# One set of stationary columns that carries values and ones: softmax-weighted values and softmax sums from the same matmuls, with a new order of two interleaved streams

## The diff under test

The stationary operand of an attention unit is 32 columns wide for each of the 16 heads. Before, 16 of them held the head's values and 16 held zeros, two heads accumulated into one strip of 32 output rows, and a second set of matmuls with ones gave the sums. Now the other 16 columns hold ones, every head has its own output of 32 rows (16 of weighted values, 16 of the sum), even heads in the left half of the bank and odd heads in the right half, and `sums` with its bank use is gone. What follows is longer: ScalarE copies the odd heads' sums and values out, each under a mask of rows (`odd_parts`), VectorE adds the even heads' parts to both and inverts the sums (`recips`), swaps the two halves of each 32 rows so that sums stand where values stand (`turn_sums`), and GpSimd multiplies (`divide_out`) in place of VectorE's `scale_out`. The order of the calls in all four engine lists and the table of PSUM banks are new.

```diff
-            def sums(i, u, mode):
-                free("sm", u, mode)
-                pe.wait_ge(S["ex"], at("ex", i, 4 * u + 4))
-                strips(bank("sm", u), lambda h: ones[:, h % 2].rearrange("p q d -> p (q d)"), u).then_inc(S["sm"], 1)
...
             def weigh(i, u, mode):
...
-                strips(bank("pv", u), lambda h: v[:, b, h, :], u).then_inc(S["pv"], 1)
+                for p in range(2):
+                    for t in range(T1):
+                        for s in range(4):
+                            m = nc.tensor.matmul(heads("pv", u)[STRIP * s:STRIP * s + STRIP, 2 * p + t, :],
+                                                 v[:, b, 8 * t + 2 * s + p, :], pts[:, s, 2 * t + p, :], start=True, stop=True)
+                m.then_inc(S["pv"], 1)
...
+            def odd_parts(i, u):
+                act.wait_ge(S["pv"], at("pv", i, u + 1))
+                if u >= 2:
+                    act.wait_ge(S["pr"], at("pr", i, u - 1))
+                nc.scalar.activation(sumT[:, u % 2], bank("pv", u)[:, D:2 * D], ACT.Copy, scale=halves[:, 0:1]) \
+                    .then_inc(S["odd"], 1)
+                nc.scalar.activation(outT[:, u % 2], bank("pv", u)[:, D:2 * D], ACT.Copy, scale=halves[:, 1:2]) \
+                    .then_inc(S["odd"], 1)
...
             def recips(i, u):
-                dve.wait_ge(S["sm"], at("sm", i, u + 1))
-                if u >= 2:
-                    dve.wait_ge(S["pr"], at("pr", i, u - 1))
-                nc.vector.reciprocal(recT[:, u % 2], bank("sm", u)[:, 0:D]).then_inc(S["iv"], 1)
-
-            def scale_out(i, u):
-                dve.wait_ge(S["pv"], at("pv", i, u + 1))
+                dve.wait_ge(S["odd"], at("odd", i, 2 * u + 2))
+                nc.vector.scalar_tensor_tensor(out=sumT[:, u % 2], in0=bank("pv", u)[:, 0:D], scalar=halves[:, 1:2],
+                                               in1=sumT[:, u % 2], op0=ALU.mult, op1=ALU.add).then_inc(S["merged"], 1)
+                nc.vector.scalar_tensor_tensor(out=outT[:, u % 2], in0=bank("pv", u)[:, 0:D], scalar=halves[:, 0:1],
+                                               in1=outT[:, u % 2], op0=ALU.mult, op1=ALU.add).then_inc(S["merged"], 1)
+                dve.wait_ge(S["merged"], at("merged", i, 2 * u + 1))
+                nc.vector.reciprocal(sumT[:, u % 2], sumT[:, u % 2]).then_inc(S["iv"], 1)
+
+            def turn_sums(i, u):
                 dve.wait_ge(S["iv"], at("iv", i, u + 1))
-                nc.vector.tensor_tensor(recT[:, u % 2], bank("pv", u)[:, 0:D], recT[:, u % 2], ALU.mult) \
-                    .then_inc(S["mu"], 1)
+                nc.vector.memset(wait_pad[:, 2:3], 0.0)
+                nc.vector.stream_shuffle(sumT[:, u % 2], sumT[:, u % 2], list(range(16, 32)) + list(range(16))) \
+                    .then_inc(S["turned"], 1)
...
+            def divide_out(i, u):
+                pool.wait_ge(S["turned"], at("turned", i, u + 1))
+                nc.gpsimd.tensor_tensor(outT[:, u % 2], outT[:, u % 2], sumT[:, u % 2], ALU.mult).then_inc(S["mu"], 1)
...
-            nc.vector.memset(v1[:], 0.0)
-            nc.vector.memset(v2[:], 0.0)
+            nc.vector.memset(v1[:], 1.0)
+            nc.vector.memset(v2[:], 1.0)
```

More of the change, by code:

```diff
@@ L208, in decoder_kernel @@
             v2 = sb("v2", [P, PAIR, H, STRIP], stack=stack)
-            recT = sb("recT", [P, 2, D], stack=stack)
+            outT = sb("outT", [P, 2, D], stack=stack)
+            sumT = sb("sumT", [P, 2, D], stack=stack)
             k1 = sb("k1", [P, 2, T1, TOK], stack=stack)
@@ L229, in use @@
             USES.append((bank_no, sem, k, stream))
[L231 to L236, removed]
+        use("k2", 0, 6, "k2_done", 1, "B")
+        use("v2", 0, 7, "v2_done", 1, "B")
+        use("cT", 0, 4, "c_lo", 2, "A")
+        use("xT", 0, 0, "hT", 1, "B")
+        use("xT", 1, 3, "hT", 2, "B")
@@ L237, in decoder_kernel @@
         use("k1", 0, 5, "k1_done", 1, "B")
-        use("k1", 1, 3, "k1_done", 2, "B")
-        use("v1", 0, 4, "v1_done", 1, "B")
+        use("q1", 0, 2, "q_split", 1, "B")
+        use("q1", 1, 3, "q_split", 2, "B")
+        use("k0", 0, 6, "k0_done", 1, "A")
         use("s", 0, 0, "nmax", 1, "B")
-        use("s", 1, 5, "nmax", 2, "B")
+        use("s", 1, 1, "nmax", 2, "B")
         use("s", 2, 2, "nmax", 3, "B")
-        use("s", 3, 6, "nmax", 4, "B")
-        use("k0", 0, 3, "k0_done", 1, "A")
@@ L245, in decoder_kernel @@
-        use("q1", 1, 1, "q_split", 2, "B")
+        use("s", 3, 4, "nmax", 4, "B")
+        use("k1", 1, 5, "k1_done", 2, "B")
+        use("v0", 0, 6, "v0_done", 1, "A")
+        use("x0T", 0, 0, "x0_lo", 1, "A")
         use("k0", 1, 7, "k0_done", 2, "A")
[L247 to L252, removed]
@@ new lines, in decoder_kernel @@
+        use("v1", 0, 5, "v1_done", 1, "B")
+        use("s", 4, 2, "nmax", 5, "B")
+        use("s", 5, 4, "nmax", 6, "B")
+        use("s", 6, 6, "nmax", 7, "B")
+        use("s", 7, 3, "nmax", 8, "B")
+        use("sT", 0, 7, "ex", 1, "B")
+        use("sT", 1, 0, "ex", 2, "B")
+        use("sT", 2, 5, "ex", 3, "B")
+        use("sT", 3, 1, "ex", 4, "B")
+        use("v1", 1, 2, "v1_done", 2, "B")
+        use("q0", 0, 6, "q0_done", 1, "A")
+        use("mT", 1, 0, "aug", 2, "B")
+        use("pv", 0, 3, "merged", 2, "B")
@@ L266, in decoder_kernel @@
+        use("q0", 1, 5, "q0_done", 2, "A")
+        use("sT", 4, 1, "ex", 5, "B")
+        use("sT", 5, 4, "ex", 6, "B")
         use("sT", 6, 6, "ex", 7, "B")
-        use("sT", 7, 4, "ex", 8, "B")
-        use("s0", 0, 5, "exp0", 1, "A")
+        use("sT", 7, 0, "ex", 8, "B")
+        use("s0", 0, 7, "exp0", 1, "A")
         use("s0", 1, 2, "exp0", 2, "A")
-        use("pr", 0, 3, "res", 1, "B")
-        use("s0", 2, 0, "exp0", 3, "A")
-        use("s0", 3, 1, "exp0", 4, "A")
-        use("k0", 2, 7, "k0_done", 3, "A")
@@ L274, in decoder_kernel @@
[L274 to L279, removed]
-        use("pt0", 0, 6, "pts0", 1, "A")
-        use("pr", 1, 5, "res", 2, "B")
+        use("s0", 2, 1, "exp0", 3, "A")
+        use("s0", 3, 5, "exp0", 4, "A")
+        use("q0", 2, 4, "q0_done", 3, "A")
+        use("pr", 0, 0, "res", 1, "B")
+        use("pv", 1, 3, "merged", 4, "B")
@@ L282, in decoder_kernel @@
+        use("k0", 2, 7, "k0_done", 3, "A")
+        use("q0", 3, 2, "q0_done", 4, "A")
+        use("k0", 3, 0, "k0_done", 4, "A")
+        use("xT", 2, 4, "hT", 3, "B")
+        use("pt0", 0, 6, "pts0", 1, "A")
+        use("v0", 1, 1, "v0_done", 2, "A")
+        use("q2", 0, 3, "q_split", 3, "B")
+        use("pr", 1, 4, "res", 2, "B")
+        use("s0", 4, 2, "exp0", 5, "A")
+        use("s0", 5, 6, "exp0", 6, "A")
         use("pt0", 1, 4, "pts0", 2, "A")
-        use("s", 8, 3, "nmax", 9, "B")
@@ L284, in decoder_kernel @@
-        use("s", 9, 2, "nmax", 10, "B")
-        use("s", 10, 7, "nmax", 11, "B")
-        use("s", 11, 6, "nmax", 12, "B")
+        use("s", 8, 7, "nmax", 9, "B")
+        use("s", 9, 3, "nmax", 10, "B")
+        use("s", 10, 1, "nmax", 11, "B")
+        use("s", 11, 0, "nmax", 12, "B")
         use("pv0", 0, 5, "ol0", 1, "A")
[L288 to L292, removed]
@@ L331, in decoder_kernel @@
[L331 to L339, removed]
+        use("xT", 3, 4, "hT", 4, "B")
+        use("pt0", 2, 7, "pts0", 3, "A")
+        use("q2", 1, 2, "q_split", 4, "B")
+        use("pv0", 1, 1, "ol0", 2, "A")
@@ new lines, in decoder_kernel @@
+        use("mT", 2, 0, "aug", 3, "B")
+        use("s", 12, 5, "nmax", 13, "B")
+        use("s", 13, 6, "nmax", 14, "B")
+        use("s", 14, 7, "nmax", 15, "B")
+        use("s", 15, 3, "nmax", 16, "B")
+        use("sT", 8, 4, "ex", 9, "B")
+        use("sT", 9, 1, "ex", 10, "B")
+        use("sT", 10, 0, "ex", 11, "B")
+        use("sT", 11, 2, "ex", 12, "B")
+        use("w0", 0, 5, "res0", 2, "A")
+        use("pt0", 3, 6, "pts0", 4, "A")
+        use("mT", 3, 7, "aug", 4, "B")
+        use("pv0", 2, 0, "ol0", 3, "A")
@@ new lines, in decoder_kernel @@
+        use("pv", 2, 3, "merged", 6, "B")
+        use("sT", 12, 2, "ex", 13, "B")
+        use("sT", 13, 7, "ex", 14, "B")
+        use("sT", 14, 1, "ex", 15, "B")
+        use("sT", 15, 6, "ex", 16, "B")
+        use("v0", 2, 4, "v0_done", 3, "A")
+        use("pv0", 3, 0, "ol0", 4, "A")
+        use("s0", 6, 7, "exp0", 7, "A")
+        use("s0", 7, 2, "exp0", 8, "A")
+        use("pv", 3, 1, "merged", 8, "B")
+        use("pt0", 4, 3, "pts0", 5, "A")
+        use("pt0", 5, 0, "pts0", 6, "A")
@@ new lines, in decoder_kernel @@
+        use("pr", 2, 6, "res", 3, "B")
+        use("pv0", 4, 4, "ol0", 5, "A")
+        use("v0", 3, 0, "v0_done", 4, "A")
+        use("pr", 3, 3, "res", 4, "B")
+        use("pt0", 6, 7, "pts0", 7, "A")
+        use("pv0", 5, 0, "ol0", 6, "A")
+        use("pt0", 7, 6, "pts0", 8, "A")
+        use("pv0", 6, 1, "ol0", 7, "A")
+        use("xT", 4, 7, "h3_lo", 1, "B")
+        use("pv0", 7, 6, "ol0", 8, "A")
+        use("xT", 5, 4, "h3_lo", 2, "B")
```

(212 more changed lines are left out.)

132 lines of the change are left out of this document (14 added, 118 removed).

## The program it belongs to

```python
# layer 1, HD = 256 // 16 = 16
h = _layernorm(x, ln1_w, ln1_b)
q, k, v = ...            # h @ qkv_w + qkv_b, split in 16 heads of 16
attn = jnp.einsum('bhtd,bhsd->bhts', q, k) * scale
attn = jnp.where(causal[None, None], neg, attn)
attn = jnp.where(tgt_mask[:, None, None, :], neg, attn)
attn = jax.nn.softmax(attn, axis=-1)
sa = jnp.einsum('bhts,bhsd->bhtd', attn, v)
x = x + sa.transpose(0, 2, 1, 3).reshape(B, T, C) @ proj_w + proj_b
h = _layernorm(x, ln2_w, ln2_b)
...                      # q from h, k and v from enc; enc_mask; softmax
x = x + ca @ out_w + out_b
h = _layernorm(x, ln3_w, ln3_b)
h = jax.nn.gelu(h @ mlp1_w + mlp1_b, approximate=False)
x = x + h @ mlp2_w + mlp2_b
```

## Where the time went without the edit

| what | value |
|---|---|
| median of 3 runs | 1453.59 us (1450.67 to 1454.27) |
| profiled execution: its own time | 1454.04 us |
| profiled execution: span in the profile | 1452.3 us |
| mean granted TensorE clock | 0.989 of full speed |
| TensorE matmul (PE) busy | 1346.7 us, 93% of the span |
| TensorE weight load (PEld) busy | 1198.7 us, 83% |
| VectorE (DVE) busy | 1008.5 us, 69% |
| ScalarE (ACT) busy | 766.1 us, 53% |
| GpSimd (POOL) busy | 312.7 us, 22% |
| share of the chain that ended last | PE 89%, of it line 1475 (sums and weighted values) 9% |

### One profiled run, no edit

One profiled execution on the slowest core, in us unless ns is written; L12 is line 12 of the kernel. 1 busy time (PEld: TensorE's weight loads), 2 busy tenths in 40 slices (PEclk: granted clock), 3 DMA queues, 4 the chain that ended last, 5 costly groups with the idle time before them and its releaser, 6 DMA issues.

```text
span 1452.3 us, 46703 instructions
## 1 busy us (share of the span) xinstructions
PE 1346.7 (93%) x18091; PEld 1198.7 (83%) x18107; DVE 1008.5 (69%) x2435; ACT 766.1 (53%) x1786; POOL 312.7 (22%) x426
## 2 busy tenths in 40 slices
PE   2689999999999999999999999999999999999966
PEld 1568898888889888888888888888888888888856
DVE  4436867676776868677686767768686777867664
ACT  3055556555564655556465555645565555546412
POOL 3021312212221221122122122212212221312200
PEclk9999999999999999999999999999999999999988
DMA  7100000000100000010000000010000001000000
GB/s 226 38 16 18 2 25 3 9 19 2 26 2 25 3 9 19 2 26 2 25 3 9 19 6 22 2 26 2 16 12 9 19 2 26 2 11 2 9 3 8
DMA packets 41686, 25.50 MB, mean 18 GB/s; under 512 B 24188, under 2 KB 40096, under 8 KB 41504
## 3 DMA queue, kind: packets, MB, share of 16 engines
q1 hardware_dynamic: 40896, 22.04, 5.6%
q0 software_dynamic: 608, 0.54, 0.1%
HBM read 18.38 MB, written 4.19 MB: 16 GB/s over the span
## 4 chain that ended last, share of the span: by engine, by line
PE 89%; issue 3%; ACT 3%; DVE 2%; POOL 1%; DMA 1%; SPq 0%; POOLq 0%; ACTq 0%; DVEq 0%
PE bank L1238 26%; PE bank L1475 9%; PE bank L1258 7%; PE bank L1378 6%; PE bank L1265 6%; PE bank L1318 5%; PE bank L1338 5%; PE bank L1465 5%; PE bank L1500 4%; PE bank L1437 4%; PE bank L1327 4%; PE bank L1401 2%; PE bank L1429 2%; PE bank L1679 1%; PE bank L1371 1%
## 5 line engine op out<-in xcount | busy, mean ns | idle before, releaser
L669 ACT ACTIVATE pts<-bank,key_add 128x512 f32<-128x512 f32 x256 | 156.8, 688 | 126.3 <-PE bank L1465 125.0
L522 POOL TENSOR_TENSOR rstd_t<-vare,minus_half 128x1 f32<-128x1 f32 x96 | 54.4, 566 | 733.8 <-DVE vare L804 733.6
L516 POOL TENSOR_TENSOR probs<-probs,rec 128x512 f32<-128x512 f32 x128 | 135.7, 1060 | 269.8 <-DVE rec L840 268.2
L907 DVE TENSOR_REDUCE nmax_t<-bank 128x4 f32<-128x512 f32 x256 | 163.0, 685 | 30.6 <-PE bank L1437 30.6
L624 ACT ACTIVATE probs<-bank,nmax_t 128x128 f32<-128x128 f32 x512 | 144.5, 383 | 17.6 <-DVE nmax_t L833 16.1
L632 ACT ACTIVATE pts_t<-bank 128x512 f32<-128x512 f32 x128 | 76.6, 598 | 111.6 <-PE bank L1327 111.6
L833 DVE TENSOR_REDUCE nmax_t<-bank 128x4 f32<-128x512 f32 x128 | 86.4, 687 | 56.2 <-PE bank L1318 56.2
L925 DVE RECIPROCAL recT<-bank 128x256 f32<-128x256 f32 x64 | 112.3, 1754 | 16.9 <-PE bank L1475 16.9
L898 DVE TENSOR_SCALAR q<-bank,halves_q,half_bias 128x128 f32<-128x128 f32 x256 | 87.4, 404 | 26.9 <-PE bank L1378 25.2
L838 DVE TENSOR_REDUCE sum<-probs 128x4 f32<-128x512 f32 x128 | 85.3, 666 | 14.0 <-ACT probs L624 13.7
L1318 PE MATMUL bank<-k,q 64*128 64x128 f32 x1024 | 74.1, 284 | 17.2 <-ACT pts L669 14.9
(11 more groups left out here) (207 smaller groups left out, 3972.2 us busy)
## 6 DMA issues: line engine op xcount, KB each, us to landing
x_in<-in_x_dram SPq DMA_DIRECT2D x16, 256.0 KB, 3.0
out_dram<-xres SPq DMA_DIRECT2D x32, 128.0 KB, 2.4
c_in<-in_ctx_dram SPq DMA_DIRECT2D x16, 192.0 KB, 3.3
stage<-in_L_xattn_mlp_w_dram SPq DMA_DIRECT2D x2, 1024.0 KB, 6.8
c_in<-in_ctx_dram SPq DMA_DIRECT2D x16, 64.0 KB, 2.2
stage<-in_L_xattn_Wq_dram SPq DMA_DIRECT2D x1, 1024.0 KB, 10.5
stage<-in_L_xattn_Wo_dram SPq DMA_DIRECT2D x8, 128.0 KB, 9.7
m_in<-in_mask_BxS_bf_dram SPq DMA_DIRECT2D x64, 16.0 KB, 5.9
```

The lines of the kernel that those rows point to most:

```text
L516: nc.gpsimd.tensor_tensor(probs0[:, g % 3], probs0[:, g % 3], rec0[:, g % 4, :].unsqueeze(2).to_broadcast([P, 4, T]), ALU.mult) \
L669: nc.scalar.activation(pts[:, s].rearrange("p h q -> p (h q)"), bank("sT", 4 * u + s)[:], ACT.Exp, bias=key_add[:, u // 2, u % 2:u % 2 + 1 ...
L907: nc.vector.tensor_reduce(nmax_t[:, :, s, :, 0], bank("s", 4 * u + s)[:].rearrange("p (t r k) -> p t r k", t=T1, r=2), AX, ALU.max, negate ...
```

## Forecast, written ahead of the run

The prediction took TensorE to bound the kernel: 1453.6 us, less 60 us for the removed matmuls, plus 8 us of new waits, gives 1402 us, with 1385 to 1425 us in 8 of 10 cases.

## Timing with the edit

Change in run time: -0.81%.

The changed kernel takes 1442.25 us (median; 1436.12 to 1447.05) against 1454.14 us before: a ratio of 0.9919, with a 95% interval of 0.9898 to 0.994. It is faster by about 12 us, or 0.8%; 52 us had been forecast. If a change counts as faster only from 2% on, this is "the same", to which the prediction gave a chance of 0.03.

What follows compares the result with a forecast made beforehand.

Steps and rivals of the forecast that it cites:

- TensorE bounds the kernel, and all that it no longer does comes off the time.: Steady turns: TensorE's matmuls are busy 85.4 to 86.3 of 88 us, so work removed there shortens the time in full.
- 64 units save 60 us, new waits give back about 8 us.: Attention units: dropping one of two matmul sets saves about 0.94 us each, 60 us in all; new waits cost 8 us.
- the 8 us of new waits: TensorE behind the longer chain: about 0.5 us per turn of new waits, some 8 us in all.
- the forecast for a steady turn: Steady turns: 3.3 us less per turn than before.
- The longer chain from the weighted values to the projection is hidden by the matmuls between them.: Between `weigh` and `attended`: about 4.4 us of chain and some hops, mostly hidden by 5 to 7 us of other matmuls.
- The 0.42 us that the prediction gives for the shuffle: VectorE, per unit: the new shuffle was put at the 0.42 us of the multiply that leaves VectorE.
- VectorE is fuller and works in order, and the chains stay open: VectorE's queue: 1.6 us of each of 64 chains stays open on TensorE, adding 102 us, to 1495 us; slower had 0.06.
- the forecast 67: VectorE in a turn: busy for some 67 of 82 us, not yet the bound.

## Review

### Why the prediction was too low, and where the expected gain went

The main cause, first: in the new order TensorE ran out of instructions in 14 of 15 steady turns, in the middle of the layer-0 scores; in the fifteenth no masks were loaded at that time. The block of its program that it needed about 26 us into a turn came late because of the mask loads for the next turn, 1024 packets of 1 or 128 bytes in about 10 us. With nothing changed but the start of these loads, the same kernel took 1407.35 us instead of 1442.25 us, and the kernel before took the same time as ever (ratio 0.9993, 0.9976 to 1.0011). So 35 of the 40 us by which the forecast of 1402 us (1385 to 1425 us) was missed are these stops and what they drew after them.

- "TensorE bounds the kernel, and all that it no longer does comes off the time." Right in the main. With the 16 matmuls of the sums in each unit replaced by one short matmul in the old order, the kernel took 1404.86 us: 47 us of a worked-out 53 us came off. (A turn, put at about 85 us, took 83.75 us; the sum doesn't use it.)
- "64 units save 60 us, new waits give back about 8 us." The second term is the step that failed: the 8 us of new waits, 0.5 us in a turn. It took the durations of the engines and what stands between the weighted values and the projection, and it took for granted that TensorE's own program is always there. In its place the runs showed 35 us that the mask loads cost. The stops alone are 24.8 us of idle time in 14 turns; four stretches of 3.4 us at half clock behind them lost about 7 us more, by estimate; and about 3 us are smaller waits that went with them, as TensorE's idle time fell by 27.9 us over the 15 turns when the loads were moved. What the supply of instructions does could not be read from the rows of busy time; the line of the instruction queue and the idle time "issue" are where it shows.
- Without the stops the forecast for a steady turn held: 3.3 us less had been expected, and with the later mask loads a turn fell from 83.75 to 80.28 us, by 3.5 us.
- "The longer chain from the weighted values to the projection is hidden by the matmuls between them." Right for the steady turns. The chain was sized at 4.4 us and has 4.8 us of work (0.48 + 0.47 on ScalarE, 0.48 + 0.47 + 1.74 + 0.44 on VectorE, 0.73 on GpSimd), and TensorE's matmuls wait there for nothing from 400 to 1000 us. Leaving out the reciprocal, 1.7 us of each chain, left a steady turn at 80.2 us. The 0.42 us that the prediction gives for the shuffle stands in none of the rows that it names; the multiply that it means takes 0.425 us in the trace of the kernel before.
- The ends were not counted, and they are the other 5 us. The last turn has layer 1 alone, its chains stand open (TensorE waits 8.5 us before the projections, where it waited 1.6 us before the change), and it takes 84.8 us instead of 81.4 us, though the removed matmuls alone had brought it to 74.8 us; leaving out the reciprocal took 5 us off it. Before the first full turn 1.6 us were added, which wasn't followed up. These ends are why even the kernel with the later mask loads stands at 1407 us.
- "VectorE is fuller and works in order, and the chains stay open" was the way to the other side, at 1495 us. VectorE is busy for about 66 us of a turn, near the forecast 67, and the chains stay open in the last turn alone. TensorE's 0.8 us before the scores of the second attention, which end with VectorE, are new, but the reciprocal isn't their cause; what is wasn't tried.

The Trainium skill, page "Runtime: NRT & Kernel Launch", section "Instruction fetch mechanics", says that instructions are streamed in blocks of 16 KiB over a DMA queue of the sequencer's own, and that the crossing of a block is mostly hidden. The trace agrees on the block (158 instruction packets, 2.59 MB) and on most of the crossings: 9 to 11 packets go in a full turn. One crossing a turn wasn't hidden in the changed kernel: 14 stops of 0.3 to 3.4 us.

Not settled: whether the packets of one byte or those of 128 bytes hold the instruction packet up, where on the way they meet, and why in the old order one packet left in the middle of the loads (20.6 to 22.3 us into a turn, with the loads from about 18 to 28 us). The old order had a packet at the end of the loads too and didn't stop; that it had more instructions in store is argued, not shown.

### What to carry to other kernels

Idle time that ends with "issue" in the middle of a straight run of matmuls, at the same instruction in every turn and of varying length, can be a late block of instructions, as it was here: look in the DMA view at what moves just before the instruction packet. Small-packet loads that nothing waits for soon can be moved to another part of the turn, as a test and as a cure; here their start with the MLP gave 35 us, and in the old order the same move gave nothing. That the MLP's longer matmuls (256 columns instead of the scores' 128) make it a good place is argued, not shown. When work is taken out of the bounding engine, price the removed work by itself: if that gives the full gain and the whole change doesn't, the loss is in the new order or in what surrounds it.

### What the runs showed of the hardware

- The 14 instruction packets of 16 KB that ended a stop took 0.9 to 1.0 us each once under way, and TensorE went on 1.3 to 1.5 us after they had landed; with tiny packets moving on another queue such a packet left 24 to 27 us into a turn, without them at 19 to 22 us.
- Four of the 14 stops, of 1.9, 2.0, 2.1 and 3.4 us, were followed, 0.8 to 1.7 us after TensorE went on, by 3.4 us at a granted clock of 0.50 (1.2 GHz); stops of 2.0 to 2.3 us in other turns had none behind them.
- The chain of waits in the changed kernel's page was of no use here: it has 65% "issue" and 18% GpSimd. The turns, cut at one recurring matmul, and TensorE's waits told where the time went.
